# Work moved into the waits of a routing search: low halves of weights on VectorE, matmuls without a reader on TensorE

**Profiler page.** One profiled execution on the slowest core, in us unless ns is written; L12 is line 12 of the kernel. 1 busy time (PEld: TensorE's weight loads), 2 busy tenths in 40 slices (PEclk: granted clock), 3 DMA queues, 4 the chain that ended last, 5 costly groups with the idle time before them and its releaser, 6 DMA issues.

```text
span 1003.2 us, 19466 instructions
## 1 busy us (share of the span) xinstructions
PE 900.3 (90%) x7496; PEld 518.6 (52%) x7496; DVE 693.5 (69%) x1305; ACT 452.2 (45%) x748; POOL 481.1 (48%) x558
## 2 busy tenths in 40 slices
PE   1676999999999999999999894699989999999995
PEld 1444666656666666656666553344444444444442
DVE  6966788878887788878886756575554455346862
ACT  3445556665566656665566644112323233233210
POOL 1537677878787787878773320210440010003833
PEclk9889999999999999999999996799999999999998
DMA  8613000000000000000013006312352334326682
GB/s 273 172 53 134 5 17 19 5 19 18 15 18 3 18 15 18 3 17 18 15 46 108 12 29 245 126 43 86 125 157 95 126 104 151 117 88 188 212 258 98
DMA packets 42415, 81.90 MB, mean 82 GB/s; under 512 B 11778, under 2 KB 12098, under 8 KB 42370
## 3 DMA queue, kind: packets, MB, share of 16 engines
q1 hardware_dynamic: 37378, 66.58, 20.0%
q0 software_dynamic: 4992, 14.70, 5.2%
HBM read 67.62 MB, written 13.65 MB: 81 GB/s over the span
## 4 chain that ended last, share of the span: by engine, by line
PE 43%; POOL 24%; DVE 15%; issue 11%; ACT 3%; DMA 1%; POOLq 1%; SPq 0%; DVEq 0%; ACTq 0%
PE ps L1180 12%; PE ps L1182 12%; PE ps L1181 12%; POOL hrs L663 11%; POOL pr L719 3%; PE ps L1186 3%; POOL rstd L650 2%; POOL dk L679 1%; DVE sm L1886 1%; POOL gate L689 1%; DVE mx L1873 1%; PE ps L1353 1%; DVE wl L1675 1%; PE ps L1557 1%; DMA big<-x_scratch,token_of 1%
## 5 line engine op out<-in xcount | busy, mean ns | idle before, releaser
L1153 ACT ACTIVATE big<-ps 128x512 f32<-128x512 f32 x64 | 38.2, 597 | 232.5 <-PE ps L1182 218.7
L663 POOL TENSOR_TENSOR hrs<-hve,neg_half 128x16 f32<-128x16 f32 x43 | 129.9, 3021 | 3.4
L2176 DVE TENSOR_SCALAR big<-big 128x512 f16<-128x512 f32 x64 | 27.7, 434 | 113.7 <-ACT big L1153 102.9
L1180 PE MATMUL ps<-w2h,big 128*128 128x512 f16 x256 | 97.0, 379 | 3.4 <-DVE big L1675 3.4
L1180 PE MATMUL ps<-big,w1h 128*128 128x512 f16 x256 | 97.0, 379 | 0.8 <-DVE big L1675 0.8
L1181 PE MATMUL ps<-big,w1h 128*128 128x512 f16 x256 | 97.0, 379 | 0.0
L1182 PE MATMUL ps<-big,w1l 128*128 128x512 f16 x256 | 97.0, 379 | 0.0
L1182 PE MATMUL ps<-w2h,big 128*128 128x512 f16 x256 | 97.0, 379 | 0.0
L1181 PE MATMUL ps<-w2l,big 128*128 128x512 f16 x256 | 97.0, 379 | 0.0
L799 POOL DMA_INDIRECT big<-x_scratch,token_of x16 | 18.2, 1137 | 146.8 <-PE ps L1186 81.1
L816 POOL DMA_INDIRECT y_fetched<-y_scratch,idx_get x32 | 38.7, 1210 | 96.9 <-DMA y_scratch<-big 87.4
(11 more groups left out here) (340 smaller groups left out, 2439.1 us busy)
## 6 DMA issues: line engine op xcount, KB each, us to landing
wst<-in_w SPq DMA_DIRECT2D x28, 1024.0 KB
x_scratch<-xn SPq DMA_DIRECT2D x16, 256.0 KB, 2.1
y_fetched<-in_w SPq DMA_DIRECT2D x4, 1024.0 KB, 14.2
out<-x_all SPq DMA_DIRECT2D x4, 1024.0 KB
pr<-in_w_attn SPq DMA_DIRECT2D x3, 1024.0 KB, 8.4
x_all<-in_w_attn SPq DMA_DIRECT2D x3, 1024.0 KB, 11.6
x_all<-in_x SPq DMA_DIRECT2D x1, 3072.0 KB, 12.6
y_scratch<-big SPq DMA_DIRECT2D x12, 256.0 KB
```

The costliest lines, as they stand in the source:

```text
L663: pool.tensor_tensor(hrs[n][:, :], hve[n][:, :], neg_half[:, :], ALU.pow).then_inc(hdev[n], 1)
L1153: act.activation(hg[f % 2], psum[f % 2][:, 512:1024], ACT.Gelu, scale=UN).then_inc(hg_r, 1)
L1180: nc.tensor.matmul(o, lh, rh, start=first, stop=False)
L2176: dve.tensor_scalar(hh[f % 2], hg[f % 2], XS, None, ALU.mult).then_inc(hh_r, 1)
```

**Starting point.**

- median of 3 runs: 1004.67 us (1001.44 to 1007.09)
- profiled execution: time, span: 1004.92 us, 1003.2 us
- PE, DVE, ScalarE, GpSimd busy: 900.3, 693.5, 452.2, 481.1 us
- granted PE clock 600 to 610, 620 to 630, 650 to 660 us: 0.88, 0.50, 1.00
- first count of the search, first PE work of `token_list`: 606.50, 631.89 us
- high digits of all experts, two operations: 0.43 and 0.42 us
- digits of expert 0's low part, two operations: 2.36 us
- first product of expert 0: 650.89 us

**Reference program.**

```python
logits = flat_x @ Wg + bg                    # N = 2048 tokens, E = 4 experts
top_vals, top_idx = top_k(logits, 2)
probs = softmax(sparse)                      # over the two chosen experts
for i in range(E):
    score = where(assigned, probs[:, i], -inf)
    sel_p, sel_idx = top_k(score, 512)       # capacity 512 tokens
    tok = flat_x[sel_idx]
    h = gelu(tok @ W1[i])                    # 512 -> 2048
    out = out.at[sel_idx].add((h @ W2[i]) * p)
```

**Modification.** PE issues 28 matmuls without a reader instead of 18 behind the last logits, 4 to 8 behind each round of the search and 22 ahead of the first token list. DVE makes the low halves of pieces 0 and 1 of expert 0's weights in quarters, six between rounds, one ahead of the first token copy and one behind it, instead of whole after it; the counter that lets the next loads start moves along. The high digits are written for expert 0 first. In the last expert the last `up` is issued one step earlier, and `down_last` finishes tile by tile.

```diff
                 row_logits(15)
-                keep_busy(b0, 18)
+                keep_busy(b0, 28)
...
+            FILL = (8, 6, 8, 5, 5, 5, 4)
             for n, (part, shift_by, R) in enumerate(ROUNDS):
...
                 last.then_inc(route_ps, 1)
+                keep_busy(psum[3][:, 512:1024], FILL[n])
...
             def down_last():
                 f = 2 * FH - 1
                 pe.wait_ge(hl_r, E * 2 * FH - 1)
-                for t in range(3):
+                for t in range(2):
                     down_tile(f - 1, t)
                 pe.wait_ge(hl_r, E * 2 * FH)
                 for t in range(2):
                     down_tile(f, t).then_inc(h_used, 1)
+                down_tile(f - 1, 2)
+                down_tile(f, 2).then_inc(h_used, 1)
                 down_tile(f - 1, 3)
-                down_tile(f, 2).then_inc(h_used, 1)
                 down_tile(f, 3).then_inc(half_used[1], 1)
...
-                    if f + 1 < 2 * FH:
+                    if f + 1 < (2 * FH if more else 2 * FH - 1):
                         up(e, f + 1)
+                    if not more and f == 2 * FH - 3:
+                        up(e, 2 * FH - 1)
...
+            keep_busy(psum[3][:, 512:1024], 22)
             token_list(0)
             keep_busy(d1, 26)
...
+            def low_quarter(n, i):
+                _, hi, lo, k = w_piece(0, n)
+                part = (slice(None), i // 2, slice(512 * (i % 2), 512 * (i % 2 + 1)))
+                dve.wait_ge(w_hi, n + 1)
+                return low(lo[part], staging(0, n).rearrange("p (k n) -> p k n", k=k)[part], WS, hi[part])
...
                 counted(n, halves[:, 1])
+                low_quarter(0, n - 1)
...
             link(dve.tensor_copy(thr_bits[:, 1], thr_half[:, 1, :]))
+            low_quarter(0, 2)
             for n in range(4, len(ROUNDS)):
                 largest(n - 1)
                 link(candidates(n))
                 counted(n, low_of)
+                last = low_quarter((n - 1) // 4, (n - 1) % 4)
+                if n == 4:
+                    last.then_inc(w_lo, 1)
...
-            link(dve.tensor_tensor(oh_hi[:, :, :, :], slot_hi[:, :, :].unsqueeze(3).to_broadcast([P, E, B, T]),
-                                   hi_id[:, :].rearrange("p (e t) -> p e t", e=E).unsqueeze(2).to_broadcast([P, E, B, T]), ALU.is_equal))
-            link(dve.tensor_tensor(oh_hi[:, :, :, :], oh_hi[:, :, :, :],
-                                   ids[:, :].unsqueeze(1).unsqueeze(3).to_broadcast([P, E, B, T]), ALU.mult))
+
+            def hi_digits(es):
+                n = es.stop - es.start
+                link(dve.tensor_tensor(oh_hi[:, es, :, :], slot_hi[:, es, :].unsqueeze(3).to_broadcast([P, n, B, T]),
+                                       hi_id[:, :].rearrange("p (e t) -> p e t", e=E)[:, es, :].unsqueeze(2).to_broadcast([P, n, B, T]), ALU.is_equal))
+                link(dve.tensor_tensor(oh_hi[:, es, :, :], oh_hi[:, es, :, :],
+                                       ids[:, :].unsqueeze(1).unsqueeze(3).to_broadcast([P, n, B, T]), ALU.mult))
+
+            hi_digits(slice(0, 1))
             lo_digits(0)
+            low_quarter(1, 2)
             tokens_listed(0)
+            low_quarter(1, 3).then_inc(w_lo, 1)
+            hi_digits(slice(1, E))
...
-            for n in range(NST):
-                low_piece(0, n)
             tokens_low(0)
             for n in range(NST, W_PIECES // 2):
                 low_piece(0, n)
```

**Predicted.** It took the DVE-PE chain of the search, then the gather up to the last turn, as the bound; behind it PE is full. Terms 2.0 + 1.9 + 1.0 + 0.4 + 0.3 gave 5.6, called about 6: 998.5 us, 994.5 to 1002.

**Effect.** Faster: a run takes 0.89% less time than it did.

The changed kernel took 993.37 us (median of 4 runs, 992.66 to 994.92) against 1003.06 us for the kernel before (4 runs, 1001.13 to 1007.09). The ratio is 0.9911 with a 95% interval of 0.9883 to 0.9939, some 8.9 us. The forecast was 998.5 us, 994.5 to 1002, so the direction was right and the size too small. The profiled execution took 994.92 us, with a span of 993.2 us. That of the kernel before took 1004.92 us, with a span of 1003.2 us.

What follows compares the result with a forecast made beforehand.

Steps and rivals of the forecast that it cites:

- The clock holds in the search: In the threshold search, matmuls in the gaps keep PE's clock at 1.00, not 0.50; second round ends about 0.85 us sooner.
- The way to a slower kernel: Search and list: PE stays at 0.50, added matmuls outlast their gaps, chain grows about 8 us, 1010 us; slower given 0.06.
- the later rounds: Five later waits of DVE for PE's sums in the search: 0.2 us saved each, 1.0 us in all.
- the digits: Search: writing the high digits of one expert, not four, gives about 0.4 us.
- 0.15 taken back: End of the search: the quarter of a low half ahead of the token copy costs 0.15 us.
- GpSimd's slower issue beside VectorE: Gather: without low halves beside it, GpSimd's fourth gather instruction starts about 1.9 us sooner relative to the list.
- the departed load: Gather: one of two 1 MB loads that landed together with the tokens has gone, worth about 1 us.
- the turns' clock: Gather: PE's turns of the four token tiles run at full clock, worth 0.4 us.
- the 0.64 us of three matmuls: End of kernel: first result ready three matmuls sooner, 0.64 us, of which 0.3 us was counted.
- the fetched partial rows: End of kernel: these may be what the first scatter's start waits for, so only 0.3 us was counted.

**Why the direction was right and the size too small.**

**The main cause of the gain** is that one of two 1 MB weight loads left the gather of the tokens, the stretch in which four tiles of tokens are fetched and PE turns (transposes) each. The change counts the first piece of weights as done in the middle of the search, so the load that waits for it starts at 620.33 us and not at 635.83. The stretch from the token copy to the first expert product fell from 17.45 to 12.20 us, 5.25 of about 9.0 us. With that counter alone moved behind the token list, so that both loads were issued beside the gather, and all else as changed, the stretch was 17.37 us and the kernel took 999.08 us against 1002.69 us for the kernel before on the same chip, a saving of 3.6 where the full change saves 8.9. (The loads were issued 0.78 us behind the copy there and 2.39 in the kernel before, so that the stretch came out as long as before is in part chance.) With the added matmuls alone, and the loads where they were, the stretch was 17.58 us; without the added matmuls, and the load early, it was 12.10.

Point by point:

- **The clock holds in the search: right.** The prediction said that matmuls without a reader would hold the clock at 1.00 through the search. The granted clock between 610 and 620 us went from 0.50 to 1.00, and the second round ended 0.82 us sooner (forecast 0.85). With the added matmuls alone the search took 30.90 us instead of 33.80. The way to a slower kernel, matmuls issued at half clock that stretch every round, did not come about: the windows from 600 to 660 us all show 1.00.
- **The later rounds and the list: undersized.** I counted 1.0 us for the later rounds, 0.4 for the digits and 0.15 taken back. The three last rounds saved 0.35 us each, the two ahead of them 0.2 as forecast, and the stretch behind the last round 0.47: the whole search saved 2.75 us, not about 2.1. The quarters of low halves that VectorE makes between the rounds cost 0.57 us in all.
- **The gather: the step that failed.** The prediction gave GpSimd's slower issue beside VectorE 1.9 us, the departed load 1 us and the turns' clock 0.4 us, 3.3 in all. Measured were 5.25, and the shares were the wrong way round: the departed load was the term sized too small, the issue the one sized too large. With 4.49 us of VectorE work put back beside the gather, and no second load, the fourth tile was issued as late as in the kernel before (7.12 us behind the copy against 7.06), yet the last turn came only 0.37 us later than in the changed kernel, and the kernel took 992.97 us. With the loads late and the issue fast, in turn, the last turn was 5.17 us later (15.35 us behind the copy against 10.18). One share stays open: in the kernel before GpSimd's first instruction was slow too (2.35 us, and 1.41 without VectorE beside it), and no run puts that back with the load gone.
- **What I did not see** is that the landing and the clock are one chain. The trace of before already showed it: PE stood 1.79 us ahead of the second turn (at 644.98 us), and the second and third turn ran at 0.50 (1.01 and 1.06 us where a turn at full clock takes 0.60). With the loads late and 42 instead of 26 matmuls to cover the wait, the clock stayed at 1.00 and the stretch took 14.64 us instead of 17.37. So in the changed kernel a late load costs 2.4 us by the landing and 2.7 by the clock that falls in the wait for it. Of the 2.7, an estimated 1.6 us is not the turns but the three matmuls without a reader behind each, which take 1.28 us at 0.50 and 0.65 at 1.00. The prediction gave the turns' clock 0.4 us, as a term apart from the load; it was worth more and came from the load, as the stretch stayed at 17.58 us with the added matmuls alone. The Trainium skill, TensorE: Matmul & The Clock Gate, HAM oscillation — how this bites in real kernels, tells of the same chain, matmuls that start cold behind each wait for a DMA. The run with both loads late agrees, with 2.2 us from the first turn behind the wait to the second, and 1.1 where the wait was covered.
- **The end: half of what it gave.** I took the 0.64 us of three matmuls and wrote 0.3, fearing that the fetched partial rows were what the first scatter waited for. The end went from 10.61 to 9.99 us. The last fetch was issued at 975.63 us, 4.9 us ahead of VectorE's start on the first result, and the first scatter (982.10 us) was released by VectorE.
- **The time itself:** the terms summed to 5.6 us, and I said 6; about 9.0 came, 2 us of the difference in the gather. The time was forecast from a median of 1004.67 us for the kernel before, of three runs; with a fourth it is 1003.06. So 1.6 of the 5.1 us between forecast and time are this start, and the other 3.5 the gain, by the medians. The lower bound of 994.5 us missed the time by 1.1 us.

The loads issued by SyncE slowed the tokens issued by GpSimd: a tile landed 4.2 us after its issue beside one load and 7.5 us beside two. The Trainium skill, DMA: Bandwidth & Descriptors, Issuing engines are not separate DMA queues, says that DMAs started by ScalarE, SyncE or GpSimd run on the same 16 engines and interleave; these traces agree, by those landings.

**What to carry to other kernels.**

When work is moved, follow the counters that move with it: here a load that started 15 us sooner was worth more than the work that was moved. Keep loads that nobody awaits yet away from a transfer that the path waits for; here one of two was moved, and moving both was not tried. Where PE must wait for a transfer all the same, cover the whole wait with matmuls and not only most of it: the work behind an uncovered wait of 3.7 us ran at half speed. The cover has to be sized anew when the clock ahead of it changes: the same 26 matmuls lasted 8.25 us in the kernel before and 5.77 at full clock, and the wait that they left bare grew from 0.36 to 3.06 us.

**What the runs showed of the hardware that was not expected.**

- PE idle 3.71 us behind 26 matmuls at full clock came back at 0.50: the turns stood 2.2, 2.1 and 1.8 us apart instead of 1.1. Idle 1.32 us in the changed kernel, it stayed at 1.00.
- The landing of a gathered tile hangs on the number of 1 MB loads beside it, and neither on PE's clock nor on VectorE: 4.2 to 4.3 us (median) in the three runs with one load, 7.3 to 7.5 in the four with two.
- Beside VectorE operations of 2048 float32 elements per partition from SBUF, GpSimd's gather instructions of 1.0 us took 1.60 to 1.89 us, and the first, 1.41 us alone, took 2.35. In the run where only the second and third were slowed, the fourth turn came 0.37 us later.
- One execution of the kernel before held a 3.23 us wait of PE that none of the other traces has; its cause is open.
